# Four cross-attention layers: the float32 projections become three float32r matmuls on halves split on chip

### What does this kernel compute?

```python
x = L0(x, ctx)          # 16 heads of 32, keys from ctx, MLP
x = L1(x, ctx, mask)    # 32 query heads on 8 key heads of 16
x = L2(x, ctx)          # 16 heads of 32, keys from normalized ctx
x = L3(ctx, x, mask)    # 16 heads of 32, 1024 keys: ctx and x, MLP
# each layer:
q, k, v = a @ Wq + bq, c @ Wk + bk, c @ Wv + bv
o = softmax(q @ k.T * scale + mask) @ v
a = norm(o @ Wo + bo + a)      # order and kind of the norm differ by layer
```

### Which lines change?

All float32 products of q, k, v and o become three float32r matmuls, as in the MLP. The 17 attention weights of a batch element are split in place: ScalarE writes the high half to space that is free at that time, and the low half overwrites the raw weight; GpSimd subtracts for all of them but layer 0's v, which is VectorE's (the MLP's stay with VectorE, but for up0 of layer 3). The transposed activations are kept as two halves: ScalarE copies the high half out of the bank and VectorE subtracts, and only then is the bank free (`ctxT`, `xT x`); where a bias or scale is applied (`xT z`, `aT`) ScalarE writes a whole tile that VectorE casts and subtracts. The attention output `at` is split chunk by chunk (ScalarE, then VectorE) after GpSimd's product. The order at the start of a batch element is now ctxT, three weight splits, norm, v, v, k. Some bias rows share space and are loaded again in the loop.

```diff
+def low_by_vector(n, name):
+    return (n, name) == (0, "v") or (name in MLP_ORDER and (n, name) != (3, "up0"))
...
-        steps = [("ctxT", c) for c in range(NC)] + [("norm", 0, "x"), v(0), k(0), v(1)] + [("xT", 0, "z", c) for c in range(NC)]
+        steps = [("ctxT", c) for c in range(NC)] + [split(0, "v"), split(0, "k"), split(0, "q")]
+        steps += [("norm", 0, "x"), v(0), v(1), k(0)] + [("xT", 0, "z", c) for c in range(NC)]
...
-    steps += [("o", n, t) for t in range(NT)]
+    steps += [("o", n, 0)] + [split(*weight) for weight in SPLIT_IN_OUT[n]] + [("o", n, t) for t in range(1, NT)]
...
                 @block.gpsimd
+                        elif step[0] == "split" and not low_by_vector(*step[1:]):
+                            n, name = step[1:]
+                            high, low = halves(n, name)
+                            pool.wait_ge(w_high_done, N_SPLIT[n, name])
+                            nc.gpsimd.tensor_tensor(low, w_raw(n, name), high.bitcast(F32), ALU.subtract).then_inc(w_low_by_pool, 1)
...
-                    def project_T(o, n, name, cols, src, chunks):
-
-                        wt = w_ap(n, name)
+                    def project_T(o, n, name, cols, src_high, src_low, chunks):
+
+                        high, low = halves(n, name)
                         for c in chunks:
-                            last = nc.tensor.matmul(o[:, :], wt[:, c, cols[0]:cols[1]], src[:, c, :],
-                                                    start=(c == 0), stop=(c == NC - 1))
+                            nc.tensor.matmul(o[:, :], high[:, c, cols[0]:cols[1]], src_high[:, c, :], start=(c == 0), stop=False)
+                            nc.tensor.matmul(o[:, :], low[:, c, cols[0]:cols[1]], src_high[:, c, :], start=False, stop=False)
+                            last = nc.tensor.matmul(o[:, :], high[:, c, cols[0]:cols[1]], src_low[:, c, :],
+                                                    start=False, stop=(c == NC - 1))
...
                             for c in range(NC):
                                 if t == 0:
-
-                                    pe.wait_ge(at_done, at_count(unit_at(n, 2 * c + 1 if n == 1 else c)))
-                                last = nc.tensor.matmul(o[:, :], at[:, c, t * P:(t + 1) * P], wt[:, c, :],
-                                                        start=(c == 0), stop=(c == NC - 1))
+                                    pe.wait_ge(at_low_done, at_count(at_unit(n, c)))
+                                nc.tensor.matmul(o[:, :], at_highs[n][:, c, cols], high[:, c, :], start=(c == 0), stop=False)
+                                nc.tensor.matmul(o[:, :], at_low[:, c, cols], high[:, c, :], start=False, stop=False)
+                                last = nc.tensor.matmul(o[:, :], at_highs[n][:, c, cols], low[:, c, :], start=False, stop=(c == NC - 1))
...
                 @block.scalar
+                        if kind in ("heads", "o") and at_chunk(step) is not None:
+                            c = at_chunk(step)
+                            act.wait_ge(at_done, at_count(at_unit(n, c)))
+                            nc.scalar.activation(at_highs[n][:, c, :], at[:, c, :], ACT.Copy).then_inc(at_high_done, 1)
...
                 @block.vector
+                        elif step in N_COPIED:
+                            high, low = (ctx_high, ctx_low) if kind == "ctxT" else (x_high, x_lows[n])
+                            dve.wait_ge(high_copied, N_COPIED[step])
+                            nc.vector.tensor_tensor(low[:, step[-1], :], bank[:, :], high[:, step[-1], :].bitcast(F32), ALU.subtract
+                                                    ).then_inc(free_of(step), 1)
...
+                        if kind in ("heads", "o") and at_chunk(step) is not None:
+                            c = at_chunk(step)
+                            dve.wait_ge(at_high_done, at_count(at_unit(n, c)))
+                            nc.vector.tensor_tensor(at_low[:, c, :], at[:, c, :], at_highs[n][:, c, :].bitcast(F32), ALU.subtract
+                                                    ).then_inc(at_low_done, 1)
```

More of the change, by code:

```diff
@@ L136, in layer_steps @@
         done = 16
-        steps = [("aT", c) for c in range(NC)] + [("norm", 1, "out"), k(0), v(0), v(1)]
+        steps = [("aT", c) for c in range(NC)] + [("norm", 1, "out"), k(0), v(0), split(2, "q"), v(1)]
         steps += [("xT", 2, "x", c) for c in range(NC)]
@@ L141, in layer_steps @@
         done = 32
-        steps = [k(0)] + [("xT", 3, "x", c) for c in range(NC)]
+        steps = [k(0)] + [("xT", 3, "x", c) for c in range(NC)] + [split(3, "v")]
         steps += in_parts([q(0), k(0, 1), q(1), v(4), k(1), v(5), k(1, 1), q(2), v(6), k(2), q(3), v(7), k(2, 1)], early(done), 18)
@@ L166, in layer_steps @@
         if kt == L.kt - 1:
-            steps.append(("heads", n, u))
+            steps += [("heads", n, u)] + [split(*weight) for weight in SPLIT_AFTER_HEADS.get((n, u), [])]
         steps += [] if n in (1, 3) else part[3:]
-    steps += [("o", n, t) for t in range(NT)]
+    steps += [("o", n, 0)] + [split(*weight) for weight in SPLIT_IN_OUT[n]] + [("o", n, t) for t in range(1, NT)]
     if n in (0, 3):
@@ L173, in layer_steps @@
             steps += [("k", 1, 0, 0)] + [v(t, 1) for t in range(NT)]
-        steps += [("split", n, 0)] + [("xT", n, "mid", c) for c in range(NC)] + [("split", n, 1)]
+        steps += [split(0, "up0")] if n == 0 else []
+        steps += [("xT", n, "mid", c) for c in range(NC)] + [split(n, "up1")]
         if n == 0:
@@ L305, in build @@
         bup = {0: sb("c_up0", [P, NFB * NC]), 3: sb("c_up3", [P, NFB * NC])}
-        row = {k: sb(f"r_{k}", [P, D]) for k in
-               ("v0", "o0", "down0", "o1", "v3", "o3", "down3")}
-        row["gamma1"], row["beta1"] = pt[:, 0, 0, :], pt[:, 0, 1, :]
+        row = {k: sb(f"r_{k}", [P, D]) for k in ("v0", "o0", "o1", "v3", "down3")}
+        row["down0"], row["o3"] = row["v0"], row["o0"]
+        row["gamma1"], row["beta1"] = xT[:, 0, :], xT[:, 1, :]
         row["v1"] = sb("r_v1", [P, 128])
@@ L361, in build, with in_whole @@
                 N_DOWN[s] = downs
-        N_SPLIT = order(("split",))
-        N_HALVES = {s: i + 1 for i, s in enumerate([s for s in STEPS if s[0] == "up" or (s[0] == "xT" and s[2] == "mid")])}
+        SPLITS = [s[1:] for s in STEPS if s[0] == "split"]
+        N_SPLIT = {weight: i + 1 for i, weight in enumerate(SPLITS)}
+        N_LOW_BY_VECTOR = {weight: i + 1 for i, weight in enumerate([g for g in SPLITS if low_by_vector(*g)])}
+        N_LOW_BY_POOL = {weight: i + 1 for i, weight in enumerate([g for g in SPLITS if not low_by_vector(*g)])}
+        def in_whole(s):
+            return s[0] in ("up", "aT") or (s[0] == "xT" and s[2] != "x")
+        N_HALVES = {s: i + 1 for i, s in enumerate([s for s in STEPS if in_whole(s)])}
+        N_COPIED = {s: i + 1 for i, s in enumerate([s for s in STEPS if s[0] == "ctxT" or (s[0] == "xT" and s[2] == "x")])}
         PV_OF = []
@@ L476, in w_landed, with w_raw, wait_source, at_chunk @@
             return w_in[i % WSLOTS], 16 * (i // WSLOTS + (i % WSLOTS >= AHEAD))
-        def halves(n, name):
-            return w_high[:, MLP_ORDER.index(name) % 2], w_low[:, WINDEX[(n, name)] % WSLOTS]
-        def w_ap(n, name):
-            return w[:, WINDEX[(n, name)] % WSLOTS]
+        high_home = {(0, "v"): hid_low[:, 0], (0, "k"): hid_low[:, 1], (0, "q"): hid_high[:, 1], (0, "o"): hid_low[:, 0],
+                     (1, "k"): hid_low[:, 1, :, 0:P], (1, "v"): hid_low[:, 1, :, P:2 * P], (1, "q"): qs[:, 2],
+                     (3, "vc"): hid_high[:, 0], (1, "o"): qs[:, 2], (2, "k"): hid_high[:, 0], (2, "v"): hid_high[:, 1],
+                     (2, "q"): at_low[:, :, :], (2, "o"): hid_low[:, 1], (3, "k"): hid_low[:, 0], (3, "q"): hid_high[:, 0],
+                     (3, "v"): hid_high[:, 1], (3, "o"): hid_low[:, 0]}
+        x_lows = [hid_high[:, 0], qs[:, 3], ks[:, 2, 1], hid_low[:, 1]]
+        at_highs = [x_high[:, :, :], hid_low[:, 1], x_high[:, :, :], hid_low[:, 1]]
+        def halves(n, name):
+            slot, cols = WINDEX[(n, name)] % WSLOTS, weight_source(WINDEX[(n, name)]).shape[2]
+            high = w_high[:, MLP_ORDER.index(name) % 2] if name in MLP_ORDER else high_home[(n, name)]
+            return high, w_low[:, slot, :, 0:cols]
+        def w_raw(n, name):
+            return weight_slot(WINDEX[(n, name)])
+        def wait_source(eng, step):
+            if in_whole(step):
+                eng.wait_ge(halves_done, N_HALVES[step])
+            else:
+                wait_moved(eng, step)
+        def at_chunk(step):
+            kind, n, u = step
+            if kind == "o":
+                return NC - 1 if u == 0 else None
+            if n == 1:
+                return u // 2 - 1 if u % 2 and u > 1 else None
+            return u - 1 if u else None
+        def at_unit(n, c):
+            return unit_at(n, 2 * c + 1 if n == 1 else c)
         def bcast(ap, cols):
@@ L764, in _ @@
```

(87 more changed lines are left out.)

77 lines of the change are left out of this document (50 added, 27 removed).

### What does the profiler show before the change?

How to read it: one execution, slowest core, us unless ns; L and a number is a source line. 1 busy time by engine, 2 the same in 40 slices (tenths; PEclk the granted TensorE clock), 3 DMA queues, 4 the chain that set the end, 5 groups by cost and what they waited for, 6 DMA issues and landing times. The chain is left out here.

```text
span 3902.5 us, 42240 instructions
## 1 busy us (share of the span) xinstructions
PE 3483.8 (89%) x15152; PEld 1958.8 (50%) x15152; DVE 1843.0 (47%) x3168; ACT 1301.3 (33%) x1468; POOL 293.8 (8%) x228
## 2 busy tenths in 40 slices
PE   6998999899799898999979899899997889989989
PEld 3474543437447454343744655434373465543437
DVE  3545543545354554364445365436444546453544
ACT  1422324252242233334224234233422323323342
POOL 3000011000100001110010000110001000011100
PEclk9999999999999999999999999999999999999999
DMA  7332143612533215351362321634136231163413
GB/s 139 62 108 44 23 78 62 90 28 97 103 68 101 42 23 88 65 85 20 108 104 66 97 34 23 108 51 79 20 108 104 66 101 30 23 114 52 71 31 108
DMA packets 153893, 275.52 MB, mean 71 GB/s; under 512 B 15596, under 2 KB 22448, under 8 KB 153668
## 3 DMA queue, kind: packets, MB, share of 16 engines
q1 hardware_dynamic: 153692, 272.74, 34.8%
HBM read 157.15 MB, written 4.19 MB: 41 GB/s over the span
## 5 line engine op out<-in xcount | busy, mean ns | idle before, releaser
L1008 ACT ACTIVATE pt<-score_banks 128x1024 f32<-128x1024 f32 x768 | 760.1, 1022 | 874.7 <-PE score_banks L847 475.5
L1154 DVE TENSOR_REDUCE mcol<-bank 128x1 f32<-128x512 f32 x512 | 348.1, 689 | 323.8 <-PE bank L815 319.6
L843 PE MATMUL score_banks<-qs,ks 99*128 99x512 f32 (+1 forms) x1280 | 431.9, 415 | 20.3 <-ACT pt L1008 17.4
L1151 DVE CUSTOM_DVE_ANT_0 bank<-bank,wide 128x512 f32<-128x512 f32 x416 | 284.7, 708 | 253.7 <-PE bank L815 253.2
L1137 DVE TENSOR_REDUCE mcol<-score_banks 128x2 f32<-128x1024 f32 x256 | 311.4, 1224 | 190.6 <-PE score_banks L806 172.5
L815 PE MATMUL bank<-ks,qs 97*128 97x512 f32 (+1 forms) x768 | 323.4, 437 | 58.0 <-DVE mcol L1154 33.4
L718 PE MATMUL bank<-xT,w 128*128 128x512 f32 x640 | 301.6, 596 | 18.3 <-ACT xT L975 14.9
L843 PEld LDWEIGHTS score_banks<-qs,ks 99*128 99x128 f32 (+1 forms) x1280 | 235.4, 191 | 160.2 <-ACT pt L1008 74.2
L815 PEld LDWEIGHTS bank<-ks,qs 97*128 97x128 f32 (+1 forms) x768 | 143.8, 189 | 288.6 <-issue 243.3
L884 PE MATMUL bank<-pt,v 128*32 128x512 f32 x2048 | 281.1, 621 | 0.2
L806 PE MATMUL score_banks<-ks,qs 97*128 97x512 f32 x512 | 269.1, 607 | 12.2 <-issue 10.8
(11 more groups left out here) (136 smaller groups left out, 4376.2 us busy)
## 6 DMA issues: line engine op xcount, KB each, us to landing
ks<-k_high SPq DMA_DIRECT2D x136, 256.0 KB, 5.7
w<-in_up SPq DMA_DIRECT2D x32, 1024.0 KB, 5.2
w<-in_down SPq DMA_DIRECT2D x32, 1024.0 KB, 5.2
qs<-q_high SPq DMA_DIRECT2D x112, 256.0 KB, 6.9
ks<-k_full SPq DMA_DIRECT2D x72, 256.0 KB, 7.1
w<-in_v SPq DMA_DIRECT2D x17, 1024.0 KB, 5.2
w<-in_q SPq DMA_DIRECT2D x16, 1024.0 KB, 5.5
qs<-q_full SPq DMA_DIRECT2D x64, 256.0 KB, 6.5
```

The costliest lines, as they stand in the source:

```text
L843: last = nc.tensor.matmul(o, k_of(g, kt // NT, kh)[0:L.row + 3, kt % NT * P:(kt % NT + 1) * P], q_of(g)[0:L.row + 3, j, :], start=True, st ...
L1008: nc.scalar.activation(pt[:, i % PTB], score_banks[:, 2 * (i % 2):2 * (i % 2) + 2, :], ACT.Exp, scale=L.scale).then_inc(exp_done, 1)
L1151: nc.vector.tensor_tensor_reduce(bank[:, :], bank[:, :], wide[:, 0, t, :], 1.0, LOWEST, ALU.add, ALU.max, col).then_inc(free_of(step), 1)
L1154: ins = nc.vector.tensor_reduce(col, bank[:, :], AX.X, ALU.max)
```

### How long did it take before?

| what | value |
|---|---|
| time, median of 3 | 3905.72 us |
| profiled execution: its own time, span | 3904.3 us, 3902.5 us |
| mean granted TensorE clock | 0.968 |
| busy PE, PEld | 3483.8 us (89%), 1958.8 us (50%) |
| busy DVE, ACT, POOL | 1843.0 us (47%), 1301.3 us (33%), 293.8 us (8%) |
| L982, ACT, high half of a 128x2048 weight | x64, 1911 ns mean |
| L1095, DVE, low half of a 128x2048 weight | x64, 2292 ns mean |
| L1002, ACT, high half of a 128x512 k | x68, 630 ns mean |
| L1108, DVE, low half of a 128x512 tile | x64, 692 ns mean |
| L694, POOL, `at` by the reciprocal sums | x64, 1270 ns mean |
| L898, PE, records of the output projection | x512 for 256 matmuls |

### Did it help?

New time over old: 1.0194, so slower.

The changed kernel took 3982.10 us, the median of 4 runs (3976.22 to 3985.90), beside 3903.97 us for the kernel before. The ratio is 1.0194, with a 95% interval from 1.0166 to 1.0221: about 76 us slower.

The account below looks back on a forecast made before the run. TensorE was taken to bound most of the kernel, but not the seams between stages. Per element a gain of 15 us against a loss of 22 gave net +7 us, +28 us in four: 3932 us, range 3865 to 3995.

Parts of the forecast that it names:

- The gain: On 260 full products per batch element: about 0.16 us saved on each, 41 us, of which 15 us were kept.
- Ahead of a first maxima pair: Products before the first pair wait for q and k to be stacked: 3 us of 9 kept per element.
- Among the maxima pairs: Some 87 products interleaved with maxima pairs: VectorE needs 1.22 us a pair, so 4 us of 14 are left.
- The start: Start of a batch element: k, the z transposes and q come about 13.5 us later, behind norm and v's move.
- the late root: First norm of an element: GpSimd subtracts k and q before the root, which comes about 13 us later.
- The other seams: Four more transposes per element: splitting activations adds 1.2 us at each, 5 us of loss.
- The output projections: Output projections save 10 us per element, but their last chunk waits 1.3 us more for ACT and DVE: 2 us kept.
- Longer holds: Splits that hold up ScalarE's exponentials and GpSimd's low halves: 4 us of loss per element.

### Why the prediction had the right side and a third of the size

The prediction was 3932 us, 28 us slower: per batch element a gain of 15 us against a loss of 22. Measured were 3982.10 us, 76 us slower by the ratio, 19 per element.

**The main cause.** The kernel became 1.94% slower because the weights and activations of the first layer are split ahead of the first norm and the first q of every batch element. The stretch from the first transpose to the first pair of row maxima took 147.4 us in four elements before and 221.9 after, 74.4 us more, and the whole span grew by 72 us; in all the rest, what the faster matmuls gained and what splitting cost came out even (2 us less). With the splitting taken out of that start alone the ratio to the kernel before fell from 1.0194 to 1.0044.

**The gain was right in size, one of its reasons was not.** The prediction kept 23 of 41 us per element for TensorE, and gave 8 of them back in the output projections. With the three matmuls in place and nothing split (the matmuls alone, below) the kernel took 3818.73 us, 0.9803 of before, 19 us per element. Ahead of a first maxima pair the reason held: the faster products only wait longer for a q to be stacked (3.55 us of idle time in one such place, 1.67 before), and they gained 11 us in four elements in all those stretches. Among the maxima pairs it did not. The prediction let VectorE's 1.22 us a pair set the pace, but where they ran without a gap the reductions then started 1.17 us apart, as fast as TensorE's product and pair (0.70 + 0.47). By the prediction's own figures, 87 products at 1.33 less 1.22 us, 10 us would have been left there and not the 4 that it kept; that these stand so near the measured 5.6 (22.4 in four elements) is luck.

**The start was mis-sized, and this is the step that failed.** The prediction had 13.5 us per element: the norm's root comes 13 us later, and v's move, k, the z transposes and the first q behind it. q came 15.5 us later (34.4 against 18.9 us after the first transpose) and the first maxima pair 18.6; measured from the kernel with the matmuls alone, as the saving was counted apart, the start cost 19.7. Two terms were left out. The z transposes, split by a cast and a subtraction on VectorE, took 7.2 us from first transpose to q instead of 4.3. And the sum priced all products at the full clock: behind the idle time that it forecast q ran at a granted 0.50 and took 5.27 us, where four float32 products had taken 3.51.

**Its cause for the late root held, but a second one stood behind it.** The prediction blamed GpSimd's two subtractions for a root that comes 13 us late. It came 12.9 us late, right behind them. But VectorE, which makes the low halves of ctxT and of v's weight before the norm's statistics, came to the variance 7.9 us late as well, so GpSimd's order alone is worth 5.0. With that order changed alone, so that the root came before the two subtractions, the root was 4.9 us earlier and the kernel still got slower, 1.0252 of before: VectorE's four normalizing instructions then took 10.57 us beside the subtractions and not 2.29.

**The other seams cost more than the 5 us given them.** Beyond the kernel with the matmuls alone, the transposes of layers 1 to 3 take 38.6 us in four elements, 9.7 per element. The prediction charged the splits at 1.2 us each, but again at full clock. What that leaves out shows in layer 1. In the timelines of the changed kernel and then of the kernel before, the transposes of x for layer 1 and the q behind them:

```profile
1290.69 1.25 PE L828 MATMUL bank<-ident,x 128*128 128x128 f32 x8 [0.81 <-DVE ks L1228]
...
1292.76 1.71 PE L828 MATMUL bank<-ident,x 128*128 128x128 f32 x8 [0.81 <-DVE qs L1203]
...
1296.09 0.77 PE L791 MATMUL bank<-x_high,qs 128*128 128x512 f32 x1 [1.61 <-DVE qs L1203]
1297.50 0.63 PE L791 MATMUL bank<-x_high,qs 128*128 128x512 f32 x1
```
```profile
1255.81 2.60 PE L753 MATMUL bank<-ident,x 128*128 128x128 f32 x16 [0.81 <-DVE ks L1112]
...
1259.30 6.25 PE L718 MATMUL bank<-xT,w 128*128 128x512 f32 x14 [0.89 <-ACT xT L975]
```

A bank is now free only when VectorE has subtracted, so q starts 5.4 us after the first transpose instead of 3.5. Then its products come 1.41 and 1.28 us apart (1296.09, 1297.50, 1298.78), three float32r matmuls that take 0.70 us at full clock; the granted clock was 0.59 from 1296.09 to 1301.00, and 1.00 for q before.

**The output projections** were put at 8 us of loss per element and cost 9.4 (37.7 us in four): the last chunks of `at` now wait for ScalarE and VectorE, and the granted clock over this stage is 0.89, where it was 1.00. In the PE rows of the changed kernel:

```profile
1167.35 0.50 PE L978 MATMUL bank<-hid_low,x_high 128*128 128x512 f32 x1 [0.85 <-DVE at_low L1316]
...
1169.89 0.50 PE L978 MATMUL bank<-hid_low,x_high 128*128 128x512 f32 x1 [1.57 <-DVE at_low L1316]
```

Longer holds on ScalarE's exponentials and on GpSimd's low halves were put at 4 us. All stretches not named so far cost under 1 us per element together, though the scores, where the exponentials are, took 3 us more. GpSimd's share can't be seen: with no low halves of attention weights made anywhere the kernel was no faster (1.0133) than without the three at the start (1.0111). ScalarE's share no run shows.

**The sum.** In the profiled executions the matmuls alone gained 86 us and splitting cost 158: half of it at the start of the elements, and a quarter each in the other transposes and in the output projections. Per element the prediction had a gain of 23 and a loss of 30 us; it was 21.5 and 39.6. Of the 9 us missing in the loss, 6 lie at the start and 5 in the transposes of layers 1 to 3; the output projections add 1, and the holds were put 3 too high.

The Trainium skill, page "TensorE: Matmul & The Clock Gate", section "Architectural detail: the array is 16× 32×32, not 1× 128×128", says that ScalarE and VectorE take their instructions strictly first in, first out, and each GpSimd core too. The trace agrees: the variance was ready at 1035.14 us (1034.36 and 0.78) and the root ran at 1039.59, behind GpSimd's second subtraction.

### What carries over to other kernels?

A product that is faster on TensorE pays where TensorE sets the pace, here in the scores, among the maxima pairs and in the output projections, and not ahead of a result that another engine awaits; price the two kinds of stretch apart. Work that prepares operands belongs where its engines sit idle, not in front of a norm, a transpose or a first q in the same engine's order. Where a forecast has TensorE waiting, price the matmuls behind the wait at the lower clock, from rows that ran at it.

### What did the runs show of the hardware?

VectorE's scaling instructions from SBUF to SBUF were held up while GpSimd subtracted. The sixteen that normalize x at the starts, minimum, median and maximum in ns, first with GpSimd's subtractions beside them (the root moved ahead), then in the changed kernel, where they come behind:

```profile
L1179 DVE TENSOR_SCALAR at<-v,mv,rstd x16: 545/2572/4797, 43.7 to 3023.1; 128x512 f32<-128x512 f32 x16
```
```profile
L1179 DVE TENSOR_SCALAR at<-v,mv,rstd x16: 545/546/547, 48.6 to 3010.4; 128x512 f32<-128x512 f32 x16
```

At each start the first two of the four, beside the two subtractions, took 4.6 to 4.8 us, about the length of one subtraction (4.55 to 4.67 us); the last two, behind them, took 545 to 547 ns. GpSimd's own time didn't grow. VectorE's statistics (L1152, BATCH_NORM_STATS2) were not held up: 694 ns beside a subtraction and without one. The Trainium skill, page "GPSIMD Engine Reference", section "Key points", says that GpSimd shares its SBUF interfaces with VectorE and contends with VectorE's two-port modes and with its instructions that have two SBUF inputs. The trace agrees that the two contend and adds a price for this scaling, almost nine times in the worst case; whether the scaling runs in such a mode no run here shows.

Three float32r matmuls of 512 columns at the lower clock (1.28 us from start to start of a product) cost more than one float32 matmul at the full one (0.86 us). The saving of the change holds only where the clock holds.
